# Attention eviction moved from VectorE to ScalarE, and two output stages instead of one

### What is the reference?

```python
x = x + attn(layernorm(x), Wqkv, q_norm_w, k_norm_w, Wo)
x = x + ffn(layernorm(x), ffn_weight, rram_variation)

# attn, 16 heads of 128
q, k, v = split(h @ Wqkv); q, k = rope(rmsnorm(q)), rope(rmsnorm(k))
scores = where(mask, q @ k.T / sqrt(128), -inf)
o = softmax(scores) @ v
return o @ Wo

# ffn
x_q = ternary(x, 0.33, 0.5)
w_rram = ternary(weight, 0.2, 0.6) + rram_variation
return x_q @ w_rram.T
```

### What does the change do?

The division by the row sum moves from VectorE to ScalarE: VectorE computes the reciprocal, and ScalarE scales `psC` into `R1` behind it, which frees `psC` for the next head. The masks of head h are queued on VectorE right after the exponential of head h is queued on ScalarE, so ahead of the reciprocal of head h-1. In the last product the output goes in turn through `sa` and `sb`, each with its own semaphore, so that an eviction waits for the store before the last one.

```diff
+    outstg2 = sb_.bitcast(F32)
...
+    dO2 = Ctr(nc, "dO2")
...
             bank_guard[par] = (cs, expv)
-            exp_of[h] = expv
+            p.wait("vector", cs, expv)
+            p.op("vector", lambda e, PT=PT: e.tensor_mul(
+                PT[:, 0:128], PT[:, 0:128], masks[:, 0:128]),
+                ins=[PT[:, 0:128]], out=PT[:, 0:128])
+            mk_of[h] = p.op("vector", lambda e, PT=PT: e.tensor_mul(
+                PT[:, 1024:1152], PT[:, 1024:1152], masks[:, 128:256]),
+                ins=[PT[:, 1024:1152]], out=PT[:, 1024:1152], sem=cv)
...
             if psc_guard is not None:
-                p.wait("tensor", cv, psc_guard)
+                p.wait("tensor", cs, psc_guard)
...
             p.wait("vector", ct, ctpv)
-            p.op("vector", lambda e, h=h: e.reciprocal(
+            rcv = p.op("vector", lambda e, h=h: e.reciprocal(
                 rinv[:, h:h + 1], psC[:, 128:129]), ins=[psC[:, 128:129]],
-                out=rinv[:, h:h + 1])
-            if h + 1 < NH:
-                emit_masks(h + 1)
+                out=rinv[:, h:h + 1], sem=cv)
+            p.wait("scalar", cv, rcv)
             oc = o_col(j, h)
-            psc_guard = p.op("vector", lambda e, h=h, oc=oc: e.tensor_scalar_mul(
-                R1[:, oc:oc + 128], psC[:, 0:128], rinv[:, h:h + 1]),
-                ins=[psC[:, 0:128], rinv[:, h:h + 1]],
-                out=R1[:, oc:oc + 128], sem=cv)
+            psc_guard = p.op("scalar", lambda e, h=h, oc=oc: e.activation(
+                out=R1[:, oc:oc + 128], in_=psC[:, 0:128], func=AF.Copy,
+                scale=rinv[:, h:h + 1]), ins=[psC[:, 0:128], rinv[:, h:h + 1]],
+                out=R1[:, oc:oc + 128], sem=cs)
...
             p.wait("vector", ct, ctm)
-            if out_guard is not None:
-                p.wait("vector", dO, out_guard)
+            osl = (8 * ci + j) % 2
+            ostg = outstg if osl == 0 else outstg2
+            osem = dO if osl == 0 else dO2
+            if out_guard[osl] is not None:
+                p.wait("vector", osem, out_guard[osl])
```

More of the change, by code:

```diff
@@ L601, in build_nc @@
         mk_of = {}
[L602 to L612, removed]
         def emit_ST(h):
@@ L665, in emit_PV @@
             p.wait("vector", ct, ctpv)
-            p.op("vector", lambda e, h=h: e.reciprocal(
+            rcv = p.op("vector", lambda e, h=h: e.reciprocal(
                 rinv[:, h:h + 1], psC[:, 128:129]), ins=[psC[:, 128:129]],
-                out=rinv[:, h:h + 1])
-            if h + 1 < NH:
-                emit_masks(h + 1)
+                out=rinv[:, h:h + 1], sem=cv)
+            p.wait("scalar", cv, rcv)
             oc = o_col(j, h)
-            psc_guard = p.op("vector", lambda e, h=h, oc=oc: e.tensor_scalar_mul(
-                R1[:, oc:oc + 128], psC[:, 0:128], rinv[:, h:h + 1]),
-                ins=[psC[:, 0:128], rinv[:, h:h + 1]],
-                out=R1[:, oc:oc + 128], sem=cv)
+            psc_guard = p.op("scalar", lambda e, h=h, oc=oc: e.activation(
+                out=R1[:, oc:oc + 128], in_=psC[:, 0:128], func=AF.Copy,
+                scale=rinv[:, h:h + 1]), ins=[psC[:, 0:128], rinv[:, h:h + 1]],
+                out=R1[:, oc:oc + 128], sem=cs)
         emit_ST(0)
-        emit_masks(0)
         for h in range(1, NH):
@@ L802, in build_nc @@
     stgR = [wstgB, ro2stgA[:, 512:1024]]
-    out_guard = None
+    out_guard = [None, None]
     built_guard = [None, None]
@@ L849, in build_nc @@
             p.wait("vector", ct, ctm)
-            if out_guard is not None:
-                p.wait("vector", dO, out_guard)
+            osl = (8 * ci + j) % 2
[3 more added lines that the diff above has]
+                p.wait("vector", osem, out_guard[osl])
             dstx = x2[:, 2048 * j + c0:2048 * j + c0 + 512]
-            evo = p.op("vector", lambda e, ps=ps, xx=dstx: e.scalar_tensor_tensor(
-                outstg[:, 0:512], ps, 0.3, xx, ALU.mult, ALU.add),
-                ins=[ps, dstx], out=outstg[:, 0:512], sem=cv)
+            evo = p.op("vector", lambda e, ps=ps, xx=dstx, o=ostg: e.scalar_tensor_tensor(
+                o[:, 0:512], ps, 0.3, xx, ALU.mult, ALU.add),
+                ins=[ps, dstx], out=ostg[:, 0:512], sem=cv)
             par_guard8[j % 2] = evo
             p.wait("gpsimd", cv, evo)
-            out_guard = p.dma("gpsimd", y_d[128 * j:128 * (j + 1), c0:c0 + 512],
-                              outstg[:, 0:512], dO)
+            out_guard[osl] = p.dma("gpsimd", y_d[128 * j:128 * (j + 1), c0:c0 + 512],
+                                   ostg[:, 0:512], osem)
         prev_mm8 = ctm
-    for cc in [dO, RNG, dC, SP[0], SP[1]] + XR:
+    for cc in [dO, dO2, RNG, dC, SP[0], SP[1]] + XR:
         p.streams["gpsimd"].append(lambda e, s=cc.sem, v=cc.v: e.wait_ge(s, v))
```

### What does the profiler show before the change?

The page is one execution under the profiler, slowest core; times in us unless marked ns, Lnnn a source line. Parts: engine busy times, 40 slices in busy tenths (PEclk is TensorE's granted clock), DMA queues, the critical chain, the costliest instruction groups (busy, mean ns, idle before and its releaser), DMA issues. The chain is left out here.

```text
span 3265.5 us, 30328 instructions; the slowest of 8 cores (3235.6 to 3265.5 us)
## 1 busy us (share of the span) xinstructions
PE 1861.6 (57%) x9600; PEld 886.4 (27%) x9600; DVE 688.8 (21%) x1428; ACT 817.1 (25%) x1568; POOL 80.3 (2%) x153
## 2 busy tenths in 40 slices
PE   1224666513346324666898899889888655213333
PEld 0111222201112111222354455445444222101111
DVE  0000000033310031000213322331331122222222
ACT  4672111543301342111121112112113200542221
POOL 0000000000000000001100000000000000000000
PEclk9999888755568655888855555555555678556666
DMA  3212111000031102222200000000001232023443
GB/s 104 78 65 59 52 52 45 0 0 1 20 90 52 45 1 65 76 76 69 83 1 7 7 7 1 7 7 2 6 7 46 83 104 78 1 66 119 114 116 102
DMA packets 72826, 156.21 MB, mean 48 GB/s; under 512 B 12992, under 2 KB 12992, under 8 KB 70368
## 3 DMA queue, kind: packets, MB, share of 16 engines
q1 hardware_dynamic: 62016, 120.61, 12.3%
q0 software_dynamic: 10656, 33.67, 3.0%
HBM read 137.47 MB, written 16.78 MB: 47 GB/s over the span
## 5 line engine op out<-in xcount | busy, mean ns | idle before, releaser
L394 PE MATMUL psA<-wchunk,R 128*128 128x512 bf16 x1280 | 318.3, 406 | 335.1 <-DVE wchunk L383 335.1
L242 PE MATMUL psD<-identb,ropeo 128*128 128x128 bf16 x320 | 84.4, 264 | 488.6 <-DVE ropeo L478 254.9
L394 PE MATMUL psB<-wchunk,R 128*128 128x512 bf16 x1280 | 289.3, 379 | 0.0
L394 PEld LDWEIGHTS psA<-wchunk,R 128*128 128x128 bf16 x1280 | 131.2, 103 | 510.1 <-issue 378.7
L845 PE MATMUL psA<-wchunk,R 128*128 128x512 bf16 x256 | 65.5, 415 | 231.9 <-DVE wchunk L832 231.2
L242 PEld LDWEIGHTS psD<-identb,ropeo 128*128 128x128 bf16 x320 | 33.5, 105 | 540.3 <-issue 540.3
L383 DVE CAST wchunk<-wstgA 128x512 bf16<-128x512 f32 x96 | 41.0, 427 | 658.0 <-PE psB L394 442.6
L626 PE MATMUL psA<-R 128*128 128x128 bf16 x576 | 163.5, 284 | 9.9 <-ACT wstgB L595 9.9
L394 PEld LDWEIGHTS psB<-wchunk,R 128*128 128x128 bf16 x1280 | 125.2, 98 | 151.0
L626 PE MATMUL psB<-R 128*128 128x128 bf16 x576 | 163.7, 284 | 0.0
L246 ACT COPY R<-psD 128x128 bf16<-128x128 bf16 x384 | 101.8, 265 | 213.2 <-PE psC L242 127.5
(11 more groups left out here) (114 smaller groups left out, 2283.8 us busy)
## 6 DMA issues: line engine op xcount, KB each, us to landing
wstgA<-wqkv SPq DMA_DIRECT2D x96, 256.0 KB, 2.8
wstgB<-wqkv SPq DMA_DIRECT2D x96, 256.0 KB, 2.9
wchunk<-x_all SPq DMA_DIRECT2D x16, 1024.0 KB, 4.9
vhbm<-PTb POOLq DMA_DIRECT2D x64, 128.0 KB, 2.1
R<-vhbm POOLq DMA_DIRECT2D x16, 512.0 KB, 4.1
wstgA<-wo SPq DMA_DIRECT2D x32, 256.0 KB, 2.7
wstgB<-wo SPq DMA_DIRECT2D x32, 256.0 KB, 2.9
R<-x_all POOLq DMA_DIRECT2D x32, 256.0 KB, 3.3
```

What stands on the lines that cost most here:

```text
L242: tv = pl.op("tensor", lambda e, s=slot, x=src_ap: e.transpose(s, x, identb[:]), sem=ct)
L394: ctm = pl.op("tensor", lambda e, d=d, t=t, ps=ps: e.matmul(ps, xlnT[:, lhs_col(t, d):lhs_col(t, d) + 128], wchunk[:, 512 * d:512 * (d + 1 ...
```

### What were the times without the change?

| What | Value |
|---|---|
| Median of 2 runs (lowest, highest) | 3268.61 us (3255.44, 3281.78) |
| Profiled execution: its time, its span | 3267.63 us, 3265.5 us |
| Spans of the 8 cores | 3235.6 to 3265.5 us |
| TensorE / VectorE / ScalarE busy | 57% / 21% / 25% |
| Mean granted TensorE clock | 0.672 of full speed |
| VectorE evictions of `psC` (L672), 128 of them | 44.3 us, 346 ns each |
| ScalarE exponentials (L639), 128 of them | 144.6 us, 1130 ns each |
| ScalarE copies of 128x128 out of `psC` (L246) | 265 ns each |
| TensorE idle before the V products, ended by L672 | 9.9 us in all |
| VectorE idle before the last evictions (L853), ended by a store of `sa` | 91.4 us, 28 times |
| Store of `sa`, issue to landing, median | 2.4 us |

### What was expected?

TensorE was taken to set the pace in attention, and late last evictions to be on the path in the last product; 5.3 + 3 + 3 + 2.5, about 14 us, off 3268.6 gave 3255 us, range 3238 to 3277.

### Did it help?

The kernel needs nearly the same time, 0.49% less.

| | Before | After |
|---|---|---|
| Median of all runs | 3263.56 us (40 runs) | 3248.36 us (41 runs) |
| Lowest run | 3248.59 us | 3239.83 us |
| Span of the profiled execution | 3265.5 us | 3255.2 us |
| VectorE / ScalarE busy | 688.8 / 817.1 us | 643.9 / 864.8 us |
| Attention, first score matmul to start of last row-sum matmul, 8 cores | 903.6 us on each | 906.0 to 906.1 us |

The ratio of the times is 0.9951, with a 95% interval of 0.9934 to 0.9967: 11 to 22 us faster, 16 us at the centre. The few disturbed executions among the runs above are left out of the ratio.

What follows compares the result with a forecast made beforehand.

Steps and rivals of the forecast that it cites:

- the next slice's weight building stands behind the last eviction on VectorE: Last product, between column slices: the claim that put the last eviction's lateness on the path, with the last store ending the kernel.
- The 90 us: Last product: VectorE's other idle time before evictions, said not to be worth that gain, since TensorE fills most of it.
- about 14 us: Last product, four column slices: lateness of the last evictions, nearly all of it expected to go with two buffers, of 3268.6 us.
- 5.3, 3, 3 and 2.5 us: Last product: lateness of the last eviction in each of the four column slices, the two 3s set between first and last.
- the first slice's 5.3 us: Last product, first column slice: TensorE to end at about 2990.0, last eviction to start at 2995.3 after the store landed.
- within 2 us: Attention, last head of each query tile: waits of 9.9 us in all to change by under 2 us either way over 8 tiles.
- the feared 58 us: Attention: the slower case, about 0.45 us for each of 128 heads if ScalarE's scaling did not hide, about 3312 us.
- the prediction's 0.3 us: Attention's second pass: ScalarE's time to scale one head, behind an exponential of 1.13 us, said to fit in 2.6 us of slack.

### Why was the prediction right, and where its sizes were off?

**The main cause.** The kernel got faster because the last eviction of each column slice of the final product no longer waits for the store of the tile before it. With one output buffer TensorE started a row tile every 3.45 us, but eviction, issue and landed store took 3.8 us, so the last of the 8 evictions of a slice started 2.1 to 4.2 us after TensorE's last matmul, 10.7 us per core over the 4 slices. With two buffers it starts 0.2 us after it, 1.0 us over the 4. The stretch from the product's first matmul to the start of its last eviction went from 280.5 to 269.7 us (mean of 8 cores). With the two buffers alone the stretches from a slice's first matmul to its last eviction were 10.6 us shorter in sum and attention was unchanged; the core spans (the median over groups of four cores with a mean granted clock of 0.673 or more, against the kernel before in the same rounds) fell by 12.3 us (11.0 to 14.6). With the attention part alone the last evictions were as late as before (11.1 us), the time did not fall (ratio 1.002, interval 0.998 to 1.0059), and the core spans grew by 5.4 us (0.7 to 7.1).

**Why that wait is on the path.** The prediction said that the next slice's weight building stands behind the last eviction on VectorE. That held. With every tile stored twice those stretches grew by 100.9 us and the whole product by 101.9 us, with the weight builds between them at 148.9 us against 147.9, and the kernel took 1.031 times as long (1.0196 to 1.0424), about 100 us more. So nothing else hides what the evictions lose. On the store, the trace of the kernel before has 2.4 us (median) from issue to landing for 256 KB. The Trainium skill, "DMA: Bandwidth & Descriptors", section "Anatomy of one DMA — SWDGE (gpsimd) path", puts about 2.0 us of a transfer down to a fixed cost that is mostly the wait for completion; the trace agrees as far as it goes, since it has the sum and not its parts.

**The 90 us that were not worth 90.** VectorE waited 91.4 us for stores before; the prediction took only the lateness at the end of each slice, about 14 us, since TensorE fills the rest. Right: with a second buffer for the eighth tile alone VectorE still waited 71.3 us for stores, and the slices were 9.8 us shorter all the same.

**The size of the lateness was too high.** The prediction had 5.3, 3, 3 and 2.5 us. The core it was read from measured 4.2, 2.7, 3.1 and 2.5 us, and the mean of all cores is 10.7 in all. The term that was mis-sized is the first slice's 5.3 us: it put TensorE's end at 5.1 + 7 x 3.45 us after its start, at 2990.0, but it ended at 2991.3.

```profile
2976.07 3.62 PE L845 MATMUL psA<-wchunk,R 128*128 128x512 bf16 x16
...
2980.16 3.61 PE L845 MATMUL psB<-wchunk,R 128*128 128x512 bf16 x16 [0.48 <-DVE sa L853]
...
2983.93 3.61 PE L845 MATMUL psA<-wchunk,R 128*128 128x512 bf16 x16 [0.15 <-DVE sa L853]
...
2987.70 3.61 PE L845 MATMUL psB<-wchunk,R 128*128 128x512 bf16 x16 [0.16 <-DVE sa L853]
...
2995.49 0.69 DVE L853 SCALAR_TENSOR_TENSOR sa<-psB,R 128x512 f32<-128x512 f32 x1 [3.07 <-DMA y<-sa]
```

A store of 3.75 us had made the evictions so late that TensorE waited too, for the banks that evictions free: the last three row tiles start 4.1, 3.8 and 3.8 us after the one before instead of 3.45, 1.3 us in sum. The prediction also took that one core for the kernel; it had the largest lateness of the eight (12.4 us; the lowest had 8.5), but it was also the slowest core of that execution.

**In attention it was "within 2 us", and cost 2.5.** The prediction said that the scaling on ScalarE would hide behind the scores of the next head, except at the last head of each query tile, where masks, reciprocal and scaling would sum to the same in another order. The first half held: 2.4 us of slack are left at each other head, so the feared 58 us did not come. The second half failed by its size. TensorE's waits there went from 9.9 to 12.5 us and attention from 903.6 to 906.1 us. The sum of the pieces is not all, since each piece has its own release: the reciprocal needs only the row sums, but behind the masks it started 0.7 us after them, and ScalarE's scaling, which needs the reciprocal, came after all three. With the scaling on ScalarE and the reciprocal ahead of the masks again, ScalarE scaled beside the masks, the waits were 9.1 us and attention took 902.7 us. So the move to ScalarE by itself cost TensorE nothing (9.1 against 9.9 us), and the new order on top of it cost 3.4 us. What the new order costs with the scaling left on VectorE is open.

**The sum.** Predicted were about 14 us and 3255 us; measured are 16 us (11 to 22) and a median of 3248.36 us. Part of that difference is the starting point: the prediction set out from 3268.61 us, the median of two runs, and the kernel before has 3263.56 us in 40 runs. From the traces, 10.8 us less in the last product and 2.5 us more in attention leave 8.3 us, less than the timed 11 to 22 us. The rest is open, and that the predicted 14 lies so near the measured 16 is in part luck: a first term 1.1 us too large, one core taken for all, and nothing for attention's 2.5 us. The traces are one execution of each kernel, and the weight builds in them move by as much: the three between slices took 161.7 us on one core of the kernel before, 141.2 us on another. The times of the two parts alone (0.9977 and 1.002, each uncertain by 0.3 to 0.4%) don't settle it. The core spans go further: 12.3 us less with the buffers alone and 5.4 us more with the attention part alone make 6.9 us less, near the 8.3 us of the traces and below the timed interval too. The kernel after has a median core span of 3236.3 us by the same count, but of the kernel before none stands on record from the same rounds. That the main cause has this sign and 10 to 12 us is shown; that it makes all of the 16 us is not.

### What carries over to other kernels?

A buffer that is reused behind a store costs no more than the lateness that has built up when something else needs the engine: compare the period of the producer (here 3.45 us) with that of evict, issue and land (3.8 us), multiply the difference by the number of tiles in a burst after the first, and take that once per burst, not the sum of the waits. Here that gives 7 x 0.35 = 2.4 us per slice, and 2.1 to 4.2 us were measured, the more where a single store was slow. A second buffer for the last tile of a burst alone can give nearly all of it. Here it gave 10.7 of the 12.3 us of core span. When work is moved from one engine to another, look at what its queue puts ahead of the piece on the path: work that could run beside the moved piece (here the masks) should not stand in front of what that piece waits for (the reciprocal).

### What was not expected of the hardware?

A store of 256 KB made twice in a row took 3.0 us from issue to landing (median), against 2.4 us made once; the reason is open. The scaling of a 128x128 block out of PSUM took 367 ns on ScalarE and 346 ns on VectorE, while a plain ScalarE copy of a bf16 block of this shape took 265 ns, so the prediction's 0.3 us, near that copy's row, was too low a price for the scaling.
